# First image of a fused convolution chain: table order, maximum, order of TensorE's last sums, norm chain and halo queues

### What is the reference?

```
x = x + L0(gn(x))   # window attention: q, k, v = 1x1 convolutions; 16 heads of size 1; windows of 4 x 4 pixels
x = x + L1(gn(x))   # 3x3 convolution, 16 -> 16
x = x + L2(gn(x))   # 4 x 4 grid of cells, each a 3x3 convolution to 48 channels, + bias, relu, split in right, up, down
x = x + L3(gn(x))   # x rounded to 8 bits by the maximum over all images, 3x3 convolution, scale, bias
```

```
attn[a, b] = q[a] * k[b] + bias[a, b]        # bias = rel_pos_h + rel_pos_w, one 16 x 16 table
attn       = softmax over b
out[a]     = sum over b of attn[a, b] * v[b]
out        = w_proj @ out + b_proj           # 1x1 convolution over the 16 channels
```

### What does the change do?

Six edits, all for the first image:

- A second bias table `first_rel` is made at the start in the order (b a), by one more add of the two parts, in front of the existing one. The first image's bias add reads it.
- The maximum over b (16 rows) is taken in four elementwise steps, 8, 4, 2 and 1 rows wide, the last one into `mx`, in place of one reduction.
- ScalarE runs an exponential on a small tile (`warm`) as its first instruction, before it waits for the constants.
- On TensorE, the numerators of chunk 5 no longer stand ahead of the denominators of chunk 6. The order becomes projection 4, denominators 6, numerators 5, numerators 6, projections 5 and 6. On VectorE, division 6 comes ahead of residual 5.
- `turn` is no longer called for image 0. Three of the stream's four statistics are taken ahead of the last residual and the fourth behind it; the stream's norm chain runs alone and the stream is normalised; only then come the statistics, the chain and the first chunk of image 1.
- The six halo copies of both inputs of image 0 are issued three by SyncE and three by ScalarE. ScalarE's stand at the end of its first attention for L1, and for L2 as a side step `halo` between `exp 0` and `qkv 1`.

```diff
-ACT_FIRST = {0: [("qkv", 0, 0), ("exp", 0, 0), ("qkv", 1, 0), ("exp", 1, 0)], 3: [("exp", 2, 0)],
+ACT_FIRST = {0: [("qkv", 0, 0), ("exp", 0, 0), ("halo", 1, 0), ("qkv", 1, 0), ("exp", 1, 0)], 3: [("exp", 2, 0)],
...
+        def send_side(eng, key, at):
+            T, s = S[key[1]], halo[key]
+            eng.dma_start(T[at + 32:at + 48, 1:HG], T[at + 16:at + 32, 0:HG - 1]).then_inc(s, 16)
+            eng.dma_start(T[at + 48:at + 64, 0:HG - 1], T[at:at + 16, 1:HG]).then_inc(s, 16)
+        def send_seam(eng, key, way):
+            T, s = S[key[1]], halo[key]
+            if way == 0:
+                eng.dma_start(T[96:112, 0], T[16:32, HG - 1]).then_inc(s, 16)
+            else:
+                eng.dma_start(T[48:64, HG - 1], T[64:80, 0]).then_inc(s, 16)
...
             def send_input(i, which):
                 sp.wait_ge(c_ready, i * 2 * NQ + (which + 1) * NQ)
-                send_half(sp, INPUT)
+                if isinstance(i, int) and i == 0:
+                    send_side(sp, INPUT, 0)
+                    send_seam(sp, INPUT, 0)
+                else:
+                    send_half(sp, INPUT)
...
+            def first_halo(which):
+                act.wait_ge(c_ready, (which + 1) * NQ)
+                send_side(act, INPUT, 64)
+                send_seam(act, INPUT, 1)
...
+            act.wait_ge(half_set, 1)
+            nc.scalar.activation(warm[:], minus_half[:], ACT.Exp).then_inc(warmed, 1)
             act.wait_ge(consts_in, N_CONST * 16)
...
             act.wait_ge(zeroed, N_ZERO)
+            first_halo(0)
             body(-1)
...
             for k in range(WROWS):
-                if k >= 1:
+                if 1 <= k < WROWS - 1:
                     first_num(k - 1)
...
+            first_num(WROWS - 2)
+            first_num(WROWS - 1)
             side_step(-2, "proj", WROWS - 2)
-            first_num(WROWS - 1)
             side_step(-2, "proj", WROWS - 1)
...
-                    rel = relb[:].rearrange("p (a b) -> p b a", b=WPX).unsqueeze(2).to_broadcast(shape)
+                    rel = first_rel.rearrange("p (b a) -> p b a", b=WPX).unsqueeze(2).to_broadcast(shape)
...
+                    first.inc(nc.vector.tensor_tensor(first_max, e[:, 0:8], e[:, 8:16], ALU.max))
+                    first.wait()
+                    for n in (4, 2):
+                        first.inc(nc.vector.tensor_tensor(first_max[:, 0:n], first_max[:, 0:n], first_max[:, n:2 * n],
+                                                          ALU.max))
+                        first.wait()
                     dve.wait_ge(scores_ready, j)
-                    first.inc(nc.vector.tensor_reduce(mx[:], e.rearrange("p b n -> p n b"), AX.X, ALU.max))
+                    first.inc(nc.vector.tensor_tensor(mx[:], first_max[:, 0], first_max[:, 1], ALU.max))
...
+                first_divide(WROWS - 1)
                 residual(0, WROWS - 2)
-                first_divide(WROWS - 1)
-                turn(0, first, None, True)
+                xb = XB[:].rearrange("p g w -> p (g w)")
+                dve.wait_ge(x1_ready, WROWS - 1)
+                for c in range(NQ - 1):
+                    first.inc(nc.vector.bn_stats(st1[:, c, :], xb[:, c * QN:(c + 1) * QN]))
+                residual(0, WROWS - 1)
+                dve.wait_ge(x1_ready, WROWS)
+                first.inc(nc.vector.bn_stats(st1[:, NQ - 1, :], xb[:, (NQ - 1) * QN:]))
+                first.hold()
+                nc.vector.bn_aggr(mv1[:], st1[:].rearrange("p c k -> p (c k)")
+                                  ).then_inc(norm_sems[1]["meanvar_ready"], 1)
+                norm(0, 1, first, mv1, dev1[:], nm1)
+                normalise_stream(1, nm1, 0)
+                dve.wait_ge(x_in, 2 * N_LOAD * 16)
+                block_stats(0, XA[:], st0, mv0, first)
+                norm(1, 0, first, mv0, nm0[:, 3:4], nm0)
+                normalise_chunk(1, 0)
...
+            flip = "p (a b) -> p b a"
+            nc.vector.tensor_tensor(first_rel.rearrange("p (b a) -> p b a", b=WPX), relb[:].rearrange(flip, b=WPX),
+                                    relw.rearrange(flip, b=WPX), ALU.add).then_inc(relb_ready, 1)
+            dve.wait_ge(relb_ready, 1)
             nc.vector.tensor_tensor(relb[:], relb[:], relw, ALU.add).then_inc(relb_ready, 1)
```

More of the change, by code:

```diff
@@ L304, in conv_block @@
         dev1 = sb("deviation1", [BP, 1])
+        warm = sb("warm", [128, B])
         ext = sb("extremes", [128, 2, B])
@@ L329, in conv_block @@
         first_den = spare[0][0:BP, 2 * E_LEN + 2 * CHUNK:2 * E_LEN + 3 * CHUNK]
+        first_rel = spare[0][0:BP, 2 * E_LEN + 3 * CHUNK:2 * E_LEN + 3 * CHUNK + WPX * WPX]
+        at_max = 2 * E_LEN + 3 * CHUNK + WPX * WPX
+        first_max = spare[0][0:BP, at_max:at_max + E_LEN // 2].rearrange("p (b n) -> p b n", b=WPX // 2)
         def first_E(j):
@@ L354, in conv_block @@
         half_set = sem("half_set")
+        warmed = sem("warmed")
         relb_ready = sem("relb_ready")
@@ L450, in send_half @@
             for at in (0, 64):
-                eng.dma_start(T[at + 32:at + 48, 1:HG], T[at + 16:at + 32, 0:HG - 1]).then_inc(s, 16)
-                eng.dma_start(T[at + 48:at + 64, 0:HG - 1], T[at:at + 16, 1:HG]).then_inc(s, 16)
-            eng.dma_start(T[96:112, 0], T[16:32, HG - 1]).then_inc(s, 16)
-            eng.dma_start(T[48:64, HG - 1], T[64:80, 0]).then_inc(s, 16)
+                send_side(eng, key, at)
+            send_seam(eng, key, 0)
+            send_seam(eng, key, 1)
         block = ctx.enter_context(nc.Block())
@@ L645, in _ @@
         def _(act):
+            def first_halo(which):
+                act.wait_ge(c_ready, (which + 1) * NQ)
+                send_side(act, INPUT, 64)
+                send_seam(act, INPUT, 1)
             def side_step(m, kind, k):
                 i = m + 2
-                if kind == "qkv":
+                if kind == "halo":
+                    first_halo(k)
+                elif kind == "qkv":
                     act.wait_ge(qkv_done, i * WROWS + k + 1)
@@ L1243, in _ @@
             dve.wait_ge(consts_in, N_CONST * 16)
+            flip = "p (a b) -> p b a"
+            nc.vector.tensor_tensor(first_rel.rearrange("p (b a) -> p b a", b=WPX), relb[:].rearrange(flip, b=WPX),
+                                    relw.rearrange(flip, b=WPX), ALU.add).then_inc(relb_ready, 1)
+            dve.wait_ge(relb_ready, 1)
             nc.vector.tensor_tensor(relb[:], relb[:], relw, ALU.add).then_inc(relb_ready, 1)
-            dve.wait_ge(relb_ready, 1)
+            dve.wait_ge(relb_ready, 2)
             first_attention()
```

### What does the profiler show before the change?

The page is one execution under the profiler, slowest core; times in us unless marked ns, Lnnn a source line. Parts: engine busy times, 40 slices in busy tenths (PEclk is TensorE's granted clock), DMA queues, the critical chain, the costliest instruction groups (busy, mean ns, idle before and its releaser), DMA issues.

```text
span 3263.8 us, 86927 instructions
## 1 busy us (share of the span) xinstructions
PE 2815.6 (86%) x39132; PEld 1191.0 (36%) x39132; DVE 2303.8 (71%) x1977; ACT 2013.4 (62%) x2317; POOL 23.3 (1%) x67
## 2 busy tenths in 40 slices
PE   3655699989999899989998999989998989899934
PEld 2552233333333333333333333333333333333312
DVE  7977993989678995899588876889589940420224
ACT  1103976767758675766767775767676666767413
POOL 0000000000000000000000000000000000000000
PEclk9776999999999999999999999999999999999977
DMA  3003666577756766587656776586757555866566
GB/s 60 10 0 50 85 76 80 78 93 101 90 77 85 105 80 87 71 112 84 85 72 90 100 90 81 76 115 71 99 72 110 76 76 71 105 95 80 71 124 119
DMA packets 95700, 269.67 MB, mean 83 GB/s; under 512 B 79824, under 2 KB 80592, under 8 KB 83408
## 3 DMA queue, kind: packets, MB, share of 16 engines
q1 hardware_dynamic: 95312, 263.86, 60.5%
HBM read 23.01 MB, written 12.85 MB: 11 GB/s over the span
## 4 chain that ended last, share of the span: by engine, by line
PE 67%; DVE 14%; ACT 9%; issue 7%; SPq 1%; DMA 1%; POOL 0%; DVEq 0%; ACTq 0%; POOLq 0%
PE conv_banks L815 41%; PE conv_banks L829 18%; ACT pair L674 4%; ACT half L674 3%; DVE half L1003 2%; PE side_banks L742 2%; PE side_banks L776 2%; DVE pair L1003 1%; DVE score_max L1092 1%; PE stat_bank L786 1%; ACT scores L660 1%; PE conv_banks L904 1%; DVE pair L1089 1%; DVE scores L1018 1%; DVE score_max L1045 1%
## 5 line engine op out<-in xcount | busy, mean ns | idle before, releaser
L815 PE MATMUL conv_banks<-pair,w_cells 128*32 128x392 f32 x17664 | 1542.4, 498 | 46.6 <-issue 34.2
L674 ACT ACTIVATE pair<-conv_banks,b_cells 32x784 f32<-32x784 f32 x1316 | 1213.9, 922 | 597.3 <-PE conv_banks L829 531.1
L829 PE MATMUL conv_banks<-half,w_cells 64*32 64x392 f32 x18432 | 875.8, 507 | 142.2 <-ACT pair L674 64.4
L815 PEld LDWEIGHTS conv_banks<-pair,w_cells 128*32 128x32 f32 x17664 | 551.1, 109 | 981.0 <-issue 922.4
L674 ACT ACTIVATE half<-conv_banks,b_cells 32x392 f32<-32x392 f32 (+1 forms) x780 | 521.0, 668 | 204.3 <-PE conv_banks L829 128.3
L829 PEld LDWEIGHTS conv_banks<-half,w_cells 64*32 64x32 f32 x18432 | 337.4, 107 | 661.8 <-issue 609.8
L1003 DVE TENSOR_SCALAR half<-conv_banks,b_cells 32x392 f32<-32x392 f32 (+1 forms) x180 | 114.4, 636 | 333.0 <-PE conv_banks L829 174.2
L1003 DVE TENSOR_SCALAR pair<-conv_banks,b_cells 32x784 f32<-32x784 f32 x220 | 227.5, 1034 | 103.5 <-PE conv_banks L829 93.3
L1016 DVE TENSOR_TENSOR scores<-qkv 128x1792 f32<-128x1792 f32 x98 | 198.0, 2020 | 112.0 <-ACT qkv L655 111.8
L660 ACT ACTIVATE scores<-scores 128x1792 f32<-128x1792 f32 x104 | 176.8, 1700 | 93.6 <-DVE scores L1094 57.4
L1026 DVE TENSOR_REDUCE score_max<-scores 128x112 f32<-128x1792 f32 x98 | 198.0, 2020 | 9.5
(11 more groups left out here) (93 smaller groups left out, 1129.7 us busy)
## 6 DMA issues: line engine op xcount, KB each, us to landing
pair<-pair SPq DMA_DIRECT2D x384, 391.9 KB, 8.6
half<-half SPq DMA_DIRECT2D x352, 192.4 KB, 5.4
x_block<-in_x SPq DMA_DIRECT2D x64, 98.0 KB, 5.4
stream<-in_x SPq DMA_DIRECT2D x64, 98.0 KB, 4.9
x_scratch<-stream SPq DMA_DIRECT2D x8, 784.0 KB, 7.6
pair<-x_scratch SPq DMA_DIRECT2D x8, 784.0 KB, 16.0
out_dram<-pair SPq DMA_DIRECT2D x32, 196.0 KB, 4.3
half<-half SPq DMA_DIRECT2D x176, 7.1 KB, 4.6
```

The lines of the kernel that those rows point to most:

```text
L674: done = nc.scalar.activation(dst, src, ACT.Relu, bias=b_ap)
L815: done = nc.tensor.matmul(conv_ps[32 * q:32 * q + 32, n + b, 0:QN], w, P[row][:, QG * s + BG * (q // 2):QG * s + BG * (q // 2 + 1), BX * ( ...
L829: done = nc.tensor.matmul(conv_ps[32 * q:32 * q + 32, n + h, 0:QN], w_all[rows, at:at + 32], T[rows, QG * u + BG * (q // 2):QG * u + BG * ...
```

### How fast was the old version?

| | us |
|---|---|
| median of 3 runs | 3272.43 |
| lowest and highest run | 3264.89, 3275.43 |
| profiled execution, its own time | 3265.59 |
| its span, first to last instruction | 3263.8 |

### Did it help?

The kernel now needs 1.2% less time.

The changed kernel takes 3231.99 us (median of four runs, 3228.94 to 3234.45), against 3270.2 us for the kernel before beside it. The ratio is 0.9883, with a 95% interval of 0.9863 to 0.9902: 38 us faster, and between 32 and 45 by the interval. The forecast was 3231. The profiled execution took 3231.13 us, 34.5 less than that of before, inside the same interval and near its low end.

A forecast was written before the change was run, and what follows sets the result against it. VectorE was taken to own most of the serial stretch to 293 us, TensorE to bound from 420 us. 26.5 + 0.6 + 8.6 + 2.1 = 37.8 us gave 3227.8 (profiled) and 3234.6 (median); forecast 3231 us, range 3220 to 3241.

The forecast's parts named there:

- Bias add and maximum: First image's 14 half chunks on VectorE: each 1.89 us shorter, 26.5 us in all, bounds 9.9 and 28.
- Start: Before the first scores: early exponential hides the 1.28 us table load, flipped table costs 0.65; net 0.6 us gained.
- TensorE keeps up in the loop: First image's score loop: TensorE needs about 16.2 us against VectorE's 17.2, so the loop stays VectorE's.
- Order of the last sums: Tail of first image: denominators 6 ahead of numerators 5 bring residual 6 from 239.25 to 232.6, 6.7 us gained.
- Lone chain: Last residual to normalised stream: 4.67 us instead of 9.06, 4.4 gained; the new order takes 2.5 back before the first add.
- Halo copies: Second input of image 0: two issuing queues cut stream end to convolution from 8.7 to 6.6 us, 2.1 gained.
- rival (c): Halo copies: two queues give nothing, copies land 8.7 us after the stream as before; 3233 us, chance 0.15 of its share.
- a full stretch from near 382 us: TensorE's uninterrupted busy stretch: the forecast is wrong if it does not start near 382 us.
- (a): First image's bias add: the stepped read is not what slows it, it stays at 3.21 us; 3248 us, chance 0.05.
- (b): Before 420 us: VectorE's next-image attention or ScalarE sets the pace, losing 10.7 us of gains; 3242 us, chance 0.08.
- (d): ScalarE: early exponential picks another table set, so function changes in the image loop cost loads; 3480 us, chance 0.02.
- (e): No change: stretch ahead of 293 us shortens but TensorE's full stretch starts at the same distance; 3271 us, chance 0.02.

The follow-up runs named there:

- the joint chain: Changed kernel with the norm chains of image 0's stream and image 1's input interleaved again; stream 4.6 us later, first add of the convolution 1.6 us later.
- the run with the seam copies: Changed kernel with four side copies from SyncE and only the two short seam copies from ScalarE; second input's convolution 8.4 us after its stream.

### Why was the prediction right, step by step?

- **Bias add and maximum: 26.5 us forecast.** Measured from the first scores to weighing 5, 176.93 us before and 150.34 after, 26.6 us. The runs that undo each half give 16.6 and 10.1 over the same way (166.99 and 160.40 us), 26.7 together. The fit through two sizes gave 2.41 us for the four steps, and they took 2.38.
- **Start: 0.6 us forecast.** The first scores moved from 25.26 to 24.55, 0.7 us. The flipped table cost 0.59 and not 0.65. The upper bound of 0.85 for it was summed wrongly: two penalties of the bias add's size are 2 x 0.17 us for 256 values, which gives 0.77.
- **TensorE keeps up in the loop.** It did: the denominators of chunk 5 were ready at 170.99 (164.76 + 6.23), 3.9 us before weighing 5.
- **Order of the last sums: 6.7 us forecast.** In the profiled execution 37.06 less 31.51, 5.55 us; by the run that undoes it, 5.9. The mechanism was right and the term too large, mostly because it was sized with 7.10 us for the denominators behind a pause; they took 8.33, and VectorE's pause was 10.32 us and not near 9.
- **Lone chain: 4.4 us forecast, less 2.5 for what it makes late.** 4.56 and 2.26 in the trace, so 2.3 were left of the 4.4 and not 1.9. The run that undoes it agrees: 4.6 at the stream, 1.6 to 2.0 at the first add. The forecast's reason holds: ScalarE's copy became what the convolution waits for.
- **Halo copies: 2.1 us forecast, none measured.** This is the step that failed. It took the time of the last issue as what sets the landing, with a fixed 4.4 us or a little more behind it. The last issue did come 2.1 us sooner, and its copy took 6.3 us to land instead of 4.2. The forecast's own rival (c) was right: with two queues the convolution starts 8.7 us after the stream, as with one.
- **Passing through.** The sum of the steps to the second input's convolution was 37.8 us, and 35.7 came: 0.7 + 26.6 + 5.55 + 4.56 - 2.26 + 0, and 0.6 between the first add and the second stream that had no term. TensorE's full stretch moved by the same 35.7 us. The forecast's own sign, a full stretch from near 382 us, came from the window of the earlier trace rows, which begins inside the stretch; its true start went from 408.81 to 373.12. Behind it the distance between the two traces wanders: by VectorE's divisions (L1047 before, L1079 after) it is 38.1 us at 1300 us of the trace before, 34.5 at 1500 and 37.8 at 2600, and 34.8 at the end of the span, with the same code in both. That the medians differ by 38.2 is no sign that the missing 2 us came back; the interval is wide enough for both.
- **The number.** The sum of the terms gave 3234.6 from the median and 3227.8 from the profiled execution. The forecast took 3231, between them, without a reason, and 3231.99 came. Two terms were too large by 3.3 us together (halo copies 2.1, order of the sums 1.2), the others came out 0.6 larger, and another 0.6 had no term, so the closeness to 1 us is luck; the shape of the gain, 26.6 of 35.7 us from the two loop edits, is not.
- **The other rivals.** (a) did not happen: the bias adds take 2.03 us. (b) neither: between the second input's convolution and the full stretch TensorE waits for ScalarE for 29 us in all (32 before) and for VectorE not at all, and yet what was gained ahead of it, 35.7 us, is there behind it.
- **Slower, or no change.** One table load was left, so (d) did not happen, and TensorE's full stretch moved with the rest, so (e) did not either.

### What carries over to other kernels?

A small table that is read in the wrong order inside a long VectorE loop is worth a second copy in the right order: here 0.59 us once bought 16.5. Before moving work behind the thing that others wait for, list what else its consumer needs, since the moved work can become the new wait and take back half of the gain or more; a pause of the same engine earlier on is the better place. To get a copy to land earlier, issue its ready parts earlier; a second queue saved issue time and gave it all back at the landing, and on ScalarE it held up a copy of q, k and v that was ready to run.

### What did the runs show of the hardware that was not expected?

**Two queues at once.** The second side copy of its half took 0.59 us to issue on SyncE and 1.69 on ScalarE when both issued together (the copy that ScalarE issues took 1.13 as the fourth in SyncE's line), the next on ScalarE 2.02, and the landing of the side copies went from 5.2 to as much as 7.2 us. Two queues for six copies ended at the same 8.7 us as one. Whether ScalarE issues faster when SyncE is silent was not tried.

**The same work at two clocks.** With the new order of the last sums, TensorE pauses for 9.6 to 12.8 us ahead of projection 4 and the denominators of chunk 6 in every run. These took 8.33 us in the changed kernel's trace, 8.36 with the joint chain, 6.84 in the run with the seam copies and 6.88 without the early exponential. The stages of the changed kernel and then of the run without the early exponential, PEclk third from the end of each row:

```profile
182.00:186.00 4.00, 4.00 (x15) 3.75 (x15) 0.00 (x0) 0.00 (x0) 0.00 (x0) 0.50 0.00 0
186.00:190.00 4.00, 4.00 (x19) 3.85 (x19) 0.00 (x0) 0.00 (x0) 0.00 (x0) 0.83 0.02 4
```

```profile
182.00:186.00 4.00, 3.29 (x13) 3.21 (x14) 0.56 (x2) 0.00 (x0) 0.00 (x0) 0.52 0.00 0
186.00:190.00 4.00, 4.00 (x23) 4.00 (x22) 0.00 (x0) 0.00 (x0) 0.00 (x0) 1.00 0.02 4
```

After the pause the granted clock is at its lower level (0.50, 1.2 GHz), and it comes back to 2.4 GHz in the middle of the work. In the changed kernel a third of the stretch from 186 to 190 is still at the lower level (0.83), so it came back at about 187.4, 4.2 us into the product that began at 183.15. Without the early exponential it came back at about 185.8 (0.52), 1.3 us into the product that began at 184.52. The same was seen at the second half of the first convolution: 4.22 us behind a pause of 2.91 in the changed kernel, 5.89 behind a pause of 3.18 with one queue. One and a half microseconds move in single traces for this reason alone, about as much as the smallest edits studied here. What decides when the clock comes back was not tried.
